# A two-layer kernel whose routed experts read their input matrices tile by tile, with a slot table in place of a row scatter and the first gate products between the first maxima

**Trace summary.** How to read it: one execution, slowest core, us unless ns; L and a number is a source line. 1 busy time by engine, 2 the same in 40 slices (tenths; PEclk the granted TensorE clock), 3 DMA queues, 4 the chain that set the end, 5 groups by cost and what they waited for, 6 DMA issues and landing times. The chain is left out here.

```text
span 1290.5 us, 19528 instructions
## 1 busy us (share of the span) xinstructions
PE 1166.9 (90%) x6050; PEld 454.4 (35%) x6051; DVE 921.9 (71%) x1477; ACT 833.0 (65%) x1545; POOL 344.5 (27%) x855
## 2 busy tenths in 40 slices
PE   6969999999999999999998699999997574999995
PEld 2512222222222222222222454444443433666664
DVE  3289999999999999999996333233338762566665
ACT  2548888898888889889888343333334430465662
POOL 0356662243222432123121200000000165022322
PEclk9759999999999999999999789899999696999995
DMA  3313321032101321110111392000000001011103
GB/s 99 119 30 69 94 70 53 28 96 60 36 28 43 88 52 36 35 62 29 37 35 34 129 407 66 16 17 24 24 1 0 1 27 54 22 41 37 43 26 114
DMA packets 63948, 73.64 MB, mean 57 GB/s; under 512 B 28386, under 2 KB 43882, under 8 KB 63346
## 3 DMA queue, kind: packets, MB, share of 16 engines
q1 hardware_dynamic: 52346, 55.49, 13.2%
q0 software_dynamic: 10592, 15.76, 4.9%
q10 hardware_dynamic: 926, 1.34, 0.3%
HBM read 42.41 MB, written 30.10 MB: 56 GB/s over the span
## 5 line engine op out<-in xcount | busy, mean ns | idle before, releaser
L1065 DVE TENSOR_REDUCE mx<-PS 128x1 f32<-128x1024 f32 x512 | 593.8, 1212 | 35.5 <-PE PS L1479 25.2
L1494 PE MATMUL PS<-big 59*128 59x512 bf16 x1024 | 295.3, 387 | 9.0 <-ACT xnT L819 1.8
L1479 PE MATMUL PS<-big 56*128 56x512 bf16 x1024 | 204.0, 390 | 21.6 <-DVE mx L1065 9.3
L819 ACT ACTIVATE ctx_sb<-PS 128x512 f32<-128x512 f32 x344 | 187.8, 604 | 29.8 <-PE PS L1494 29.8
L819 ACT ACTIVATE xn_rows<-PS 128x512 f32<-128x512 f32 x340 | 185.7, 605 | 23.1 <-PE PS L1494 22.9
L819 ACT ACTIVATE xnT<-PS 128x512 f32<-128x512 f32 x340 | 185.7, 605 | 20.7 <-PE PS L1494 20.7
L1142 DVE TENSOR_TENSOR ctx_sb<-xcT,PS 128x512 f32<-128x512 f32 x128 | 87.9, 687 | 142.3 <-PE PS L1604 74.4
L1494 PEld LDWEIGHTS PS<-big 59*128 59x128 bf16 x1024 | 73.0, 93 | 324.8 <-ACT ctx_sb L819 98.1
L859 ACT ACTIVATE xcT<-PS,col_sb 128x512 f32<-128x512 f32 x128 | 87.8, 687 | 140.7 <-PE PS L1596 124.6
L642 POOL TENSOR_SCALAR neg_m<-mx 128x1 f32<-128x1 f32 x256 | 68.9, 287 | 378.2 <-DVE mx L1065 378.2
L1596 PE MATMUL PS<-xnT,w_bufs 128*128 128x512 f32 x256 | 134.5, 608 | 0.2 <-ACT xcT L859 0.2
(11 more groups left out here) (240 smaller groups left out, 1203.4 us busy)
## 6 DMA issues: line engine op xcount, KB each, us to landing
o_dram<-o_sum SPq DMA_DIRECT2D x64, 256.0 KB, 2.0
big<-in_w_all SPq DMA_DIRECT2D x4, 3072.0 KB, 26.1
big<-parts_dram POOLq DMA_DIRECT2D x42, 128.0 KB, 4.6
w_bufs<-o_dram SPq DMA_DIRECT2D x4, 1024.0 KB, 5.5
w_bufs<-in_w SPq DMA_DIRECT2D x16, 256.0 KB, 2.7
xg_dram<-v_cols POOLq DMA_DIRECT2D x4, 780.0 KB, 12.2
late<-xg_dram SPq DMA_DIRECT2D x48, 65.0 KB, 1.8
big<-parts_dram SPq DMA_DIRECT2D x58, 48.0 KB
```

The costliest lines, as they stand in the source:

```text
L819: nc.scalar.activation(probs[i % SLOTS][:, r, :], PS[:, SB + n % SLOTS, :], ACT.Exp, scale=DH ** -0.5).then_inc(exp_done, 1)
L1065: v.tensor_reduce(mx[:, b % 2, 2 * u + half:2 * u + half + 1], PS[:, MB + 2 * half:MB + 2 * half + 2, :].rearrange("p b n -> p (b n)"), AX ...
L1479: mm = pe.matmul(PS[:, MB + 2 * half + k, :], q_all[rows_of, h, t * P:(t + 1) * P], k_all[rows_of, h, half * CH:(half + 1) * CH], start=Tr ...
L1494: pe.matmul(PS[:, SB + n % SLOTS, :], k_all[rows_of, h, at:at + P], q_all[rows_of, h, qc * CH:(qc + 1) * CH], start=True, stop=True).then_ ...
```

**Starting point.**

- median of 3 runs: 1295.79 us (1295.3 to 1296.53)
- the profiled execution: 1292.26 us
- its span (first to last instruction): 1290.5 us
- busy: PE, DVE, ACT: 1166.9 us (90%), 921.9 us (71%), 833.0 us (65%)
- busy: POOL, PEld: 344.5 us (27%), 454.4 us (35%)
- mean granted clock of PE: 0.938

**Computes.**

```
xn = layernorm(x)                  # first layer
s  = gru(xn)                       # hidden, gate = xn @ W.T; a scan along the tokens
g  = silu(ffn0(xn))                # convolution, 16-head attention over all tokens, 8 dense experts
x  = x + s * g
xn = layernorm(x)                  # second layer
h  = rmsnorm(xn) * w_norm
u, z = h @ W_in.T;  lam = sigmoid(silu(u) @ W_dt.T + b)
s  = xn + (scan(lam, u) * silu(z)) @ W_out.T
for each of 16 experts e:          # every token keeps its 2 best of 16
    y   = (silu(xn @ W1[e]) * (xn @ W3[e])) @ W2[e]
    out = out + combine[:, e] * (layernorm(y) * gamma[e] + beta[e])
x  = x + s * silu(out)
```

**Patch.**

1. **Gate products between maxima.** `gates(0)` and `gates(1)` come before the first maxima, `gates(2)` to `gates(7)` one behind each of the first six groups of maxima. They use four banks of their own (GD_BANKS). The first maxima wait for the gates' operands no longer, and the wait for all gate results comes behind the eight leading groups. POOL does `mix_gates` 0 and 1 before the first `split_maxima`, 2 and 3 behind it. The bias of V is one product of 512 columns for four tiles.
2. **Slot table.** `clear_slots` and the 32 scatters of rows are gone, and with them the `find_rows` of each tile. SP writes the normed tokens to `xn_dram` in token order. DVE builds two tables of zeros and ones in bf16, which slot within a tile (`in_tile`) and which tile (`of_tile`, also times the token's number; POOL makes its second half). In a new step R, PE multiplies them (`find_slots`, 32 products of 96 columns), and DVE works out for all 48 tiles the token of each slot and the row of its output (`place_tokens`, between its two recurrences).
3. **Tiles are gathered.** POOL fetches the 128 token rows of a tile with an indirect DMA (`gather_slots`), four gathers and four scatters by turns.
4. **Weights are streamed.** SP brings W1 and W3 of the tile's expert (512 KB) into a ring of four places; only W2 is resident (two DMAs of 2 MB).
5. **Turned product.** In `hidden_slots` the weights are the stationary operand and the 128 tokens move through: eight products of 128 columns. The result has the inner index on the partitions, as `outputs` wants it, so `turn_hidden` and `copy_hidden` are gone.
6. POOL does the products with silu(z) of the first half of the inner values, DVE those of the second. The rings of hidden values and outputs have 4 and 16 places, the last four tiles are normed as groups of 2, 1 and 1, and all loops of the routed experts are written out (no Fori).

```diff
+NT = 16 * -(-((2 * N + (P - 1) * E1) // P) // 16)
+GROUPS = [*(range(i, i + 4) for i in range(0, NT - 4, 4)), range(NT - 4, NT - 2), range(NT - 2, NT - 1),
+          range(NT - 1, NT)]
+XT, RING = 4, 16
...
+                    pe.matmul(bank, ones_row[:, :], row("bv")[0:1, :], start=True, stop=False)
                     for i in range(TC):
                         t = c * TC + i
-                        pe.matmul(bank[:, i * P:(i + 1) * P], xcT[:, t * P:(t + 1) * P],
-                                  mat("qkv")[:, 2 * P:3 * P], start=True, stop=False)
-                        last = pe.matmul(bank[:, i * P:(i + 1) * P], ones_row[:, :], row("bv")[0:1, :],
-                                         start=False, stop=True)
+                        last = pe.matmul(bank[:, i * P:(i + 1) * P], xcT[:, t * P:(t + 1) * P],
+                                         mat("qkv")[:, 2 * P:3 * P], start=False, stop=(i == TC - 1))
...
+            def gates(i):
+                if i == 0:
+                    pe.wait_ge(proj_act, PROJ.n("Q", C - 1))
+                    pe.wait_ge(rest_set, 2 * C)
+                elif i < C:
+                    pe.wait_ge(proj_act, PROJ.n("V", i - 1))
                 else:
-                    pe.wait_ge(proj_act, PROJ.n("V", c - C))
-                at = c % 2 * P
-                first("GD", c, project(mat("gru")[:, at:at + P], xnT[:, 1:N + 1])(c // 2))
+                    pe.wait_ge(proj_act, PROJ.n("GD", i - C))
+                at = i % 2 * P
+                project(mat("gru")[:, at:at + P], xnT[:, 1:N + 1])(i // 2)(PS[:, GD_BANKS[i % C], :]).then_inc(proj_mm, 1)
...
 
-            pe.wait_ge(proj_act, PROJ.total)
-            pe.wait_ge(identb_set, 1)
-            pe.wait_ge(ones_in, 32)
+            gates(0)
+            gates(1)
+            pe.wait_ge(proj_act, PROJ.n("V", C - 1))
             for g in range(LEAD):
                 maxima_half(g, 0)
                 maxima_half(g, 1)
+                if g + 2 < 2 * C:
+                    gates(g + 2)
+            pe.wait_ge(proj_act, PROJ.total)
+            pe.wait_ge(ones_in, 32)
...
-            def load_tile(n, k):
-                sp.dma_start(xt[:, k, :], xg_dram[bass.ds(n * P, P), :]).then_inc(xt_in[k], 16)
...
+            for c in range(C):
+                sp.wait_ge(norm3, (c + 1) * TC)
+                sp.dma_start(xn_dram.rearrange("(t p) d -> p t d", p=P)[:, c * TC:(c + 1) * TC, :],
+                             xn2[:, c * TC:(c + 1) * TC, :]).then_inc(xn_out, 16)
+
+            sp.wait_ge(te_set, 1)
+            for n in range(NT):
+                if n >= W_RING:
+                    sp.wait_ge(g_mm, n - W_RING + 1)
+                e = sp.value_load(te_i[0:1, bass.ds(n, 1)], min_val=0, max_val=E1 - 1)
+                sp.dma_start(w_ring[:, n % W_RING, :].unsqueeze(1),
+                             w_in[bass.ds(e, 1), :, :].rearrange("e p f -> p e f")).then_inc(w_ring_in[n % W_RING], 16)
...
-            for t in range(T):
-                for k in range(2):
-                    pool.indirect_dma_start(xg_dram[:, :], bass.IndirectOffsetOnAxis(ap=pos_i[:, k, t:t + 1], axis=0),
-                                            xn_rows[:, t, :], None).then_inc(scattered, 16)
...
+            for k in range(2):
+                pool.wait_ge(far_set, k + 1)
+                nc.gpsimd.tensor_tensor(of_tile[k][:, :, 0:NT], of_tile[k][:, :, NT:2 * NT],
+                                        row("iota")[:, k * T + 1:(k + 1) * T + 1].unsqueeze(2).broadcast_to([P, T, NT]),
+                                        ALU.mult).then_inc(number_set, 1)
+
+            pool.wait_ge(lam_scan, 1)
+            for c in range(C):
+                pool.wait_ge(second_act, SECOND_ACT.n("Z", c))
+                nc.gpsimd.tensor_tensor(lam[0][:, c * CH:(c + 1) * CH], lam[0][:, c * CH:(c + 1) * CH], z_tmp[c],
+                                        ALU.mult).then_inc(z0_used, 1)
+
+            def gather_slots(n):
+                if n >= XT:
+                    pool.wait_ge(xt_mm, n - XT + 1)
+                pool.indirect_dma_start(xt[:, n % XT, :], None, xn_dram[:, :],
+                                        bass.IndirectOffsetOnAxis(ap=token[:, n:n + 1], axis=0))\
...
+            for n in range(NT):
+                gather_slots(n)
+                if n >= 15 and n % 4 == 3:
+                    scatter_outputs((n - 15) // 4)
+            for i in range((NT - 12) // 4, len(GROUPS)):
+                scatter_outputs(i)
...
+            for k in range(2):
+                v.tensor_tensor(of_tile[k][:, :, NT:2 * NT], row("iota")[:, 0:NT].unsqueeze(1).broadcast_to([P, T, NT]),
+                                far[:, k, :].unsqueeze(2).broadcast_to([P, T, NT]), ALU.is_equal).then_inc(far_set, 1)
+            for k in range(2):
+                v.tensor_tensor(in_tile[:, k, :, :], row("iota").unsqueeze(1).broadcast_to([P, T, P]),
+                                near[:, k, :].unsqueeze(2).broadcast_to([P, T, P]), ALU.is_equal).then_inc(in_tile_set, 1)
+                dve.wait_ge(number_set, k + 1)
+                v.tensor_scalar(of_tile[k][:, :, NT:2 * NT], of_tile[k][:, :, NT:2 * NT], col("token"), None, ALU.mult)\
+                    .then_inc(of_tile_set, 1)
...
+            def recur(j):
+                dve.wait_ge(second_mm, SECOND_MM.n("M"))
+                dve.wait_ge(second_act, SECOND_ACT.n("M", j * C + C - 1))
                 ch.step(v.scalar_tensor_tensor(u[j][:, :], lam[j][:, :], 1.0, u[j][:, :], ALU.subtract, ALU.mult))
-                ch.step(v.tensor_tensor_scan(lam[j][:, :], lam[j][:, :], u[j][:, :], 0.0, ALU.mult, ALU.subtract))
-            for j in range(2):
-                for c in range(C):
-                    dve.wait_ge(second_act, SECOND_ACT.n("Z", j * C + c))
-                    v.tensor_tensor(lam[j][:, c * CH:(c + 1) * CH], lam[j][:, c * CH:(c + 1) * CH], z_tmp[c],
-                                    ALU.mult).then_inc(z_used, 1)
+                v.tensor_tensor_scan(lam[j][:, :], lam[j][:, :], u[j][:, :], 0.0, ALU.mult, ALU.subtract)\
+                    .then_inc(lam_scan, 1)
...
+                ch.step(v.scalar_tensor_tensor(slot_f[:, :], found[:, 0:NT], float(P), found[:, NT:2 * NT],
+                                               ALU.mult, ALU.add))
+                ch.step(v.scalar_tensor_tensor(slot_f[:, :], slot_f[:, :], float(P), spare, ALU.subtract, ALU.subtract))
+                ch.step(v.scalar_tensor_tensor(slot_f[:, :], found[:, 0:NT], 1.0, slot_f[:, :], ALU.min, ALU.mult))
+                ch.step(v.tensor_tensor(slot_f[:, :], slot_f[:, :], spare, ALU.add))
+                ch.step(v.tensor_copy(dest[:, :], slot_f[:, :]))
+                v.tensor_scalar(token[:, :], dest[:, :], N - 1, None, ALU.bitwise_and).then_inc(token_set, 1)
...
+            recur(0)
+            place_tokens()
+            recur(1)
...
+            def find_slots(bank):
+                for k in range(2):
+                    pe.wait_ge(in_tile_set, k + 1)
+                    pe.wait_ge(of_tile_set, k + 1)
+                    for t in range(T):
+                        last = pe.matmul(bank[:, 0:2 * NT], in_tile[:, k, t, :], of_tile[k][:, t, :],
+                                         start=(k == 0 and t == 0), stop=(k == 1 and t == T - 1))
+                return last
...
-            def hidden_slots(n, k):
-                e = expert(n)
...
+            def hidden_slots(n):
+                pe.wait_ge(w_ring_in[n % W_RING], 16 * (n // W_RING + 1))
...
                 for b, w in ((H1B, 0), (H3B, F1)):
-                    mm = pe.matmul(PS[:, b + k % 2, :], xtT[:, k % 4, :], big[:, bass.ds(e * W_ALL + w, F1)],
-                                   start=True, stop=True)
+                    for f in range(0, F1, P):
+                        mm = pe.matmul(PS[:, b + n % 2, f:f + P], w_ring[:, n % W_RING, w + f:w + f + P],
+                                       xtT[:, n % 4, :], start=True, stop=True)
                 mm.then_inc(g_mm, 1)
...
-                for f in range(F1 // P):
-                    mm = pe.transpose(PS[:, GB, f * P:(f + 1) * P], hid[:, k % 2, f * P:(f + 1) * P], ident)
-                mm.then_inc(gt_mm, 1)
...
+                turn_slots(n)
+            hidden_slots(0)
+            for n in range(NT):
+                if n + 1 < NT:
+                    hidden_slots(n + 1)
+                if n > 0:
+                    outputs(n - 1)
+                if n + 3 < NT:
+                    turn_slots(n + 3)
+            outputs(NT - 1)
```

399 lines of the change are left out of this document (165 added, 234 removed).

**Effect.** The edit saved 3.9% of the run time.

The changed kernel takes 1245.59 us (median of 4 runs, 1244.13 to 1246.4), the kernel before 1295.55 (4 runs, 1294.2 to 1296.53): a ratio of 0.9614, 95% interval 0.9597 to 0.963, 50 us less. The forecast was 1250, the range 1239 to 1270. The profiled execution after took 1246.12 with a span of 1244.2, 46.3 less than the span of before; the sum of the forecast's terms was 46.4. The two profiled executions themselves differ by 46.1 (1292.26 and 1246.12). The other 3.8 of the 50 are spread and no mechanism: the profiled execution of before lay 3.3 under its median, that of after 0.5 over its own.

The account below looks back on a forecast made before the run. PE and DVE fill the attention, PE the routed experts, with waits between. Gains 11.4 + 12 + 21.5 + 1.5 = 46.4 off the profiled 1292.26 give 1245.9; plus 3.53 to the median, 1249.4, forecast 1250, range 1239 to 1270.

Parts of the forecast that it names:

- the start: Start of the attention: earlier first maxima and ACT ready for its first exponential at 75.3, not 86.68; gain 11.4 us.
- the end: End of the kernel: POOL's last eight scatters start 4.9 behind the last hidden product, not 6.41; gain 1.5 us.
- the loop: Loop of 48 expert tiles: a tile takes 2.78 us on PE instead of 3.15; gain 21.5 us.
- routing: Routing to the first expert tile: POOL's 32 scatters go, first hidden product at about 1082.2, not 1094.53; gain 12 us.
- 47 x 2.78 + 1.78: Expert loop, first hidden product to end of the last: 132.4 us, and 134.4 with 2 for the first tiles.
- rival (a): Expert loop: the feed paces it, a gather costing POOL 1.6 us and not 1.27; 1270 us, chance 0.20.
- (c): Expert loop not shorter: the chain of product, silu, multiply and output through ACT and DVE paces it; 1267 us, chance 0.04.
- Rival (d): Expert loop: new stationary operands per 128 columns are not hidden, 0.21 us an instruction; 1324 us, slower, chance 0.04.
- They fill the 9.99 us ... and overrun them by about 1.9: Routing: DVE's added compares and waits for POOL's products fill DVE's idle time before its recurrence, overrunning by 1.9 us.
- some 0.25 each: 1.7: Routing: seven small slot-table operations on DVE between the recurrences take some 0.25 us each, 1.7 together.
- held up by the scan: Routing: POOL's half of the silu(z) products is held up by DVE's second scan, as its scatter was, 4.09 against 0.97.
- Rival (b): Attention's entry gives nothing, ACT or the split of the first maxima coming as late as before; 1261 us, chance 0.14.

Follow-up runs that it names:

- the second execution of the changed kernel: The changed kernel, nothing edited, timed again beside the version with three edits: 1246.13 us, ratio 0.9618 against the kernel before.

**Why the prediction was right, and where it was wrong.**

- **The sum (46.4, measured 46.3).** That they agree to 0.1 is luck. By the table the start gave 1.6 less than forecast (9.8 at the first recurrence) and the end 0.7 less, the loop gave 2.0 more and routing 0.2 more. In the second execution of the changed kernel, of nearly the same span, the start gave less still and the loop more.
- **The loop (21.5, measured 23.5).** The mechanism is the one forecast. The price of an instruction of 128 columns, 0.111, held to the digit: 16 in 1.78, a tile 2.79. The step that failed is the count "47 x 2.78 + 1.78": between the first hidden product and the end of the last stand 48 of them, but only 45 outputs and 45 turns, since three tiles are turned ahead and three outputs follow (the 24 instructions at 1204.87). This makes the sum 2.0 too long. Of the 2 us set aside for slow first tiles 1.4 came in this execution and none in the second. POOL's gathers took 0.97 in the loop, like the scatters, so rival (a) did not come; nor did (c), PE waiting for no other engine; four places in the ring were enough, and two are not. Rival (d), weight loads that are not hidden, is refuted in the loop itself: 768 loads beside 768 instructions, PE's idle time 0.1 us in 134. From the figures of the Trainium skill (TensorE: Matmul & The Clock Gate, Back-to-back issue gap) the prediction worked out, as an estimate, that a column costs 2.5 times as much at 128 as at 512. This does not hold for these float32 instructions: 0.111 for 128 columns and 0.43 for 512.
- **Routing (12, measured 12.2).** The sum was right by luck, and its terms were not. "They fill the 9.99 us ... and overrun them by about 1.9" failed: the recurrence started 13.1 behind the row numbers, as before (13.2). "some 0.25 each: 1.7" for the slot table failed: 5.5, because POOL's products held up DVE. The prediction let DVE's scans hold POOL and did not ask what POOL's products do to short operations of DVE. So "held up by the scan" failed as well: POOL's half ran beside the slot table and was through at 1051.96, before the second scan. The loss was made good by the recurrence, by the output projection, which starts 0.8 behind the scan and not 1.9, and by the first tile, 1.9 behind the last add and not 2.9. The lower bound of 7 does not follow either: the projection at 1072.5 gives 8.9 by the prediction's own steps. The scatters themselves are shown as the wait that went.
- **The start (11.4, measured 10.3 and, in another execution, 6.4).** Rival (b) did not come. ACT's issue of loads was named as "what is late next", and it was, but by a second way: PE waited for these loads to 75.29, when ACT had been ready. Two terms were off in opposite directions: a group took 2.3 and not 2.6 (gate products at 52.48, 54.74, 57.01), and the loads of head 0, put at 47.7, ended a wait of PE only at 50.04 where V was done before them. V's end, "no later than that, an estimate", held in one execution (46.85) and not in the other (49.60), and was given no price: without the merged bias 5.8 us are lost.
- **The end (1.5, measured 0.8).** The last eight scatters started 4.99 behind the last hidden product, forecast 4.9; 0.7 was lost behind them, within what one execution can tell.
- **The median.** 3.53 was added to get from one execution to the median. A single execution before and a single one after differ from their medians by different amounts; this is the step by which 1250 missed 1245.6.

**What to carry to other kernels.**

When an engine fills a stage, count its instructions by columns and choose the operand that leaves the result as the next product wants it: here this was worth 16.5 to 17.9 us of 156. A product moved to POOL is not free because DVE is the busy one: look for DVE's short operations that run beside it, and put them where POOL is idle. And when a head start is won, look at who issues the loads of what comes next: handing twelve of them to an engine that was free was worth 6.7 us here, beside a head start of 9.8, and POOL's order of work stood right behind as the next wait.

**What was not expected of the hardware.**

- DVE and POOL hold each other up in both directions. A DVE operation on 48 elements took 0.21 without POOL's products and 1.19 to 1.22 beside POOL's products of 1.23; the same four POOL products took 4.93 in all beside such short operations and 11.91 beside DVE's recurrence. The Trainium skill (SBUF — State Buffer, Who interferes with whom) calls the shared ports an exclusive lock that the first one takes for its whole instruction, and both numbers agree with it.
- The clock that PE was granted in 34.85 to 50 us was 0.77 in one execution of the changed kernel and 0.65 in another, whose first exponential came 4 us later. PE had no idle time in this stretch in either. At 1.00, in another kernel with the same entry, the first exponential came no earlier, since the loads of head 0 were then awaited.
- The loads of 512 KB took 4.4 us to land, by the median, in one execution of the changed kernel and 4.0 in the other; other kernels with four places gave 3.6 to 4.4, and the one with two 3.4. The loads of the ring of two are the faster ones and the only ones that PE waited for. That the depth itself makes a load later is not shown.
